# Attention unrolled, value products of two neighbouring units done together

**Profiler page.** How to read it: one execution, slowest core, us unless ns; L and a number is a source line. 1 busy time by engine, 2 the same in 40 slices (tenths; PEclk the granted TensorE clock), 3 DMA queues, 4 the chain that set the end, 5 groups by cost and what they waited for, 6 DMA issues and landing times. The chain is left out here.

```text
span 1283.5 us, 23308 instructions
## 1 busy us (share of the span) xinstructions
PE 1106.5 (86%) x7511; PEld 888.7 (69%) x7512; DVE 715.9 (56%) x1398; ACT 529.1 (41%) x1481; POOL 587.2 (46%) x866
## 2 busy tenths in 40 slices
PE   6887899999668999989998999876489888888883
PEld 5776678888546888878886888665376666666662
DVE  5975767652476788778886888556611111111110
ACT  4311222020366777767775777223322222222221
POOL 6430254353677566655564665200533444444442
PEclk9988899999798999999999999988599999999997
DMA  8332463339729464736564530689746676767674
GB/s 288 121 99 99 149 175 105 113 111 184 192 89 234 95 181 114 184 101 173 136 147 135 142 111 36 229 326 362 198 111 137 144 149 145 149 147 149 145 158 69
DMA packets 90935, 196.81 MB, mean 153 GB/s; under 512 B 8352, under 2 KB 49824, under 8 KB 89248
## 3 DMA queue, kind: packets, MB, share of 16 engines
q1 hardware_dynamic: 77312, 146.37, 39.6%
q0 software_dynamic: 13536, 49.29, 17.9%
HBM read 132.71 MB, written 62.91 MB: 152 GB/s over the span
## 5 line engine op out<-in xcount | busy, mean ns | idle before, releaser
L943 POOL TENSOR_SCALAR a_prob<-a_prob,a_inverse 128x256 f32<-128x256 f32 x512 | 242.0, 494 | 181.9 <-DVE a_inverse L959 181.7
L886 ACT ACTIVATE a_prob<-a_s,a_neg_max 128x256 f32<-128x256 f32 x512 | 236.1, 474 | 57.2 <-DVE a_neg_max L1045 57.1
L1580 PE MATMUL e_g<-gu,e_x_t 128*128 x752 | 154.8, 360 | 11.6 <-issue 9.0
L1580 PEld LDWEIGHTS e_g<-gu,e_x_t 128*128 128x128 f32 x752 | 140.5, 193 | 32.6 <-issue 32.2
L1045 DVE TENSOR_REDUCE a_neg_max<-a_s 128x4 f32<-128x1024 f32 x128 | 153.1, 1196 | 8.3 <-PE a_s L800 8.3
L812 PE MATMUL a_t<-ident,a_prob 128*128 128x128 f32 x1024 | 140.0, 282 | 19.4 <-POOL a_prob L943 19.3
L1542 POOL DMA_INDIRECT out<-e_y,e_token_now x47 | 75.5, 1605 | 164.1 <-DMA out<-e_y,e_token_now 146.5
L812 PEld LDWEIGHTS a_t<-ident,a_prob 128*128 128x128 f32 x1024 | 118.1, 144 | 23.7 <-POOL a_prob L943 22.6
L843 PE MATMUL a_o<-a_w_hi,a_c_hi 128*128 128x512 f32 x256 | 113.8, 444 | 3.8 <-DVE a_x L980 3.8
L1654 DVE COPY e_y<-e_y 128x512 f32<-128x512 f32 x47 | 32.5, 692 | 136.2 <-PE e_y L1596 132.6
L892 ACT COPY a_prob_t<-a_t 128x512 f32<-128x512 f32 x128 | 75.4, 589 | 80.2 <-PE a_t L812 79.9
(11 more groups left out here) (195 smaller groups left out, 2008.0 us busy)
## 6 DMA issues: line engine op xcount, KB each, us to landing
rounded<-q_scr SPq DMA_DIRECT2D x128, 256.0 KB, 5.4
gu<-gu SPq DMA_DIRECT2D x8, 1792.0 KB, 16.6
kv_raw<-ctx_t SPq DMA_DIRECT2D x16, 512.0 KB, 6.5
space<-x SPq DMA_DIRECT2D x16, 512.0 KB, 5.4
q_scr<-q_q_hi SPq DMA_DIRECT2D x32, 256.0 KB, 2.6
q_scr<-q_q_lo SPq DMA_DIRECT2D x32, 256.0 KB, 3.3
rounded<-k_scr SPq DMA_DIRECT2D x32, 256.0 KB, 8.0
a_x<-x SPq DMA_DIRECT2D x8, 1024.0 KB, 6.3
```

The costliest lines, as they stand in the source:

```text
L886: e = act.activation(prob[:, u % RING, r, :], ps_s[u % 2][:, r, :], ACT.Exp, bias=neg_max[:, u % RING, r:r + 1], accum_out=total[:, u % RI ...
L943: e = pool.tensor_scalar(prob[:, u % RING, r, :], prob[:, u % RING, r, :], inverse[:, u % RING, r:r + 1], 1.0, ALU.mult, ALU.mult)
L1580: mm = pe.matmul(ps_g[par][:].rearrange("p a b -> p (a b)"), x_t[par][:, k, :], gu[:, k, bass.ds(e * G, G)], start=k == 0, stop=k == KC - 1)
```

**Starting point.**

- median of 3 runs: 1282.06 us (1280.45 to 1284.21)
- span of the profiled execution: 1283.5 us
- a stretch in the attention loop, 560 to 660 us: TensorE busy: 96.26 us
- the same, VectorE, ScalarE, GpSimd busy: 80.02, 70.38, 57.63 us
- the same, granted TensorE clock: 0.98
- 310 to 470 us (batch 0 and the start of batch 1): TensorE waited for scaled probabilities of GpSimd: 17.7 us
- mean time of one value product (128x32 weights, 128 columns), pipelined: 283 ns

**Task.**

```python
q = q * cos + _rotate_half(q) * sin
k = k * cos + _rotate_half(k) * sin
k = jnp.repeat(k, N_REP, axis=1)
v = jnp.repeat(v, N_REP, axis=1)
scores = jnp.einsum('bhqd,bhkd->bhqk', q, k) * scale
probs = jax.nn.softmax(scores, axis=-1)
ctx = jnp.einsum('bhqk,bhkd->bhqd', probs, v)
ctx = ctx.transpose(0, 2, 1, 3).reshape(nb, q_len, N_HEADS * HEAD_DIM)
return jnp.einsum('bsf,fe->bse', ctx, Wo)
```

**Change tried.** The loop over batches is gone: all 128 units are written out, and every buffer number, address and count waited for is a constant. The value rows are read where the first stage left them, without copies. The value products of units n-4 and n-3 are done together in each even step n, and none in odd steps; for this the transposed probabilities have three buffers in place of two. The load of one block of gate/up weights waits for the last value product, where it waited for the last transpose. Each group of four units is taken out of PSUM in step n = 6, 10, ... as before. Engines no longer pass through counters that only marked a wait.

```diff
-        T_LAG, V_LAG = 2, 3
+        TOTAL = B * UNITS
+        T_LAG = 2
         RING = 4
+        TURNED = 3
...
-        v = [sb(f"v{i}", [P, QT, KVD]) for i in range(2)]
         prob = sb("prob", [P, RING, REP, S])
-        prob_t = sb("prob_t", [P, 2, QT, REP * P])
+        prob_t = sb("prob_t", [P, TURNED, QT, REP * P])
...
-        ident, v_all = keep["ident"], keep["v"]
+        ident, v = keep["ident"], keep["v"]
...
-        def batches(eng, one, last):
-
-
-            one(0, 0, 0)
-            one(1, 1, 1)
-            with eng.Fori(1, B // 2) as pair:
-                one(pair * 2, 0, 2)
-                one(pair * 2 + 1, 1, 2)
-            last()
+            return x if p == B - 1 else x1
+
+        def values_after(n):
+
+
+            return (n - 4, n - 3) if n % 2 == 0 and n >= 4 else ()
+
+        def groups_after(n):
+
+
+            return (n - 6) // GROUP if n >= 6 and (n - 6) % GROUP == 0 else None
+
+        LAST = TOTAL + 2
...
-                sp.wait_ge(t_ready, B * UNITS)
+                sp.wait_ge(pv_done, TOTAL)
                 load_gu(sp, io, keep, KC - 2)
...
+                def scores(n):
+                    b, u = n // UNITS, n % UNITS
                     g, t = u // QT, u % QT
-                    pe.wait_ge(exp_done, b * UNITS + u + 1)
+                    if n >= 2:
+                        pe.wait_ge(exp_done, n - 1)
                     if u == 0:
-                        pe.wait_ge(k_in[par], (b - par) * 32 + 64)
+                        pe.wait_ge(k_in[b % 2], (b // 2 + 1) * 64)
                     if u % (2 * QT) == 0:
                         pe.wait_ge(q_in[g // 2], (b + 1) * 64)
                     for r in range(REP):
-                        mm = pe.matmul(ps_s[u % 2][:, r, :], q[:, g, r, t * P:(t + 1) * P], k[par][:, g, :],
+                        mm = pe.matmul(ps_s[u % 2][:, r, :], q[:, g, r, t * P:(t + 1) * P], k[b % 2][:, g, :],
                                        start=True, stop=True)
                     mm.then_inc(s_ready, 1)
...
-                def value(b, par, u, before):
+                def values(n):
+                    b, u = n // UNITS, n % UNITS
                     g, t = u // QT, u % QT
-                    n = b * UNITS + u
-                    if u == 0:
-                        pe.wait_ge(v_copied, b + 1)
-                    if u % GROUP == 0 and (before or u):
-                        pe.wait_ge(c_raw_done, b * (UNITS // GROUP) + u // GROUP)
+                    if n % GROUP == 0 and n:
+                        pe.wait_ge(c_raw_done, n // GROUP)
                     pe.wait_ge(pt0_done, n + 1)
                     pe.wait_ge(pt1_done, n + 1)
                     for c in range(QT):
                         for r in range(REP):
                             mm = pe.matmul(ps_v[r * HD:(r + 1) * HD, g % 2, t * P:(t + 1) * P],
-                                           v[par][:, c, g * HD:(g + 1) * HD], prob_t[:, u % 2, c, r * P:(r + 1) * P],
+                                           v[:, b * QT + c, g * HD:(g + 1) * HD], prob_t[:, n % TURNED, c, r * P:(r + 1) * P],
                                            start=c == 0, stop=c == QT - 1, tile_position=(0, r * HD))
                     mm.then_inc(pv_done, 1)
...
-                def batch(b, par, before):
-                    for u in range(UNITS):
-                        scores(b, par, u)
-                        if u >= T_LAG:
-                            turn(b, u - T_LAG, before == 0 and u == T_LAG)
-                        elif before:
-                            turn(b - 1, u - T_LAG + UNITS)
-                        if u >= V_LAG:
-                            value(b, par, u - V_LAG, before)
-                        elif before:
-                            value(b - 1, 1 - par, u - V_LAG + UNITS, 1)
-                        if u >= O_FIRST and before:
-                            o = u - O_FIRST
-                            output(b - 1, 1 - par, o // O_STEPS, o % O_STEPS, before == 1)
-                        elif u < O_FIRST and before == 2:
-                            o = u - O_FIRST + UNITS
-                            output(b - 2, par, o // O_STEPS, o % O_STEPS, False)
-
-                def end():
-                    b, par = B - 1, (B - 1) % 2
-                    for u in range(UNITS, UNITS + V_LAG):
-                        if u - T_LAG < UNITS:
-                            turn(b, u - T_LAG)
-                        value(b, par, u - V_LAG, 1)
-                    for o in range(UNITS - O_FIRST, UNITS):
-                        output(b - 1, 1 - par, o // O_STEPS, o % O_STEPS, False)
-                    for o in range(UNITS):
-                        output(b, par, o // O_STEPS, o % O_STEPS, False)
-
-                batches(pe, batch, end)
+                for n in range(LAST + 1):
+                    if n < TOTAL:
+                        scores(n)
+                    if T_LAG <= n < TOTAL + T_LAG:
+                        turn(n - T_LAG)
+                    for one in values_after(n):
+                        values(one)
+                    if UNITS + O_FIRST <= n < TOTAL:
+                        output(n - UNITS - O_FIRST)
+                for i in range(TOTAL - UNITS - O_FIRST, TOTAL):
+                    output(i)
...
+                for n in range(LAST + 1):
+                    if T_LAG <= n < TOTAL + T_LAG:
+                        copy_t(n - T_LAG)
+                    if n < TOTAL:
+                        exps(n)
+                    if groups_after(n) is not None:
+                        split(groups_after(n))
...
-                def batch(b, par, before):
-                    if before == 2:
-                        dve.wait_ge(pv_done, (b - 1) * UNITS)
-                    dve.tensor_copy(v[par][:], v_all[:, bass.ds(b * QT, QT), :]).then_inc(v_copied, 1)
...
+                for n in range(LAST + 1):
+                    b, u = n // UNITS, n % UNITS
+                    if 1 <= n <= TOTAL:
+                        invert(n - 1)
+                    if n < TOTAL:
+                        dve.wait_ge(s_ready, n + 1)
+                        dve.tensor_reduce(neg_max[:, n % RING, :], ps_s[n % 2][:], AX.X, ALU.max,
                                           negate=True).then_inc(max_done, 1)
-                        if before and u < V_LAG:
-                            after(b - 1, u + UNITS)
-                        if u >= T_LAG:
-                            after(b, u, before == 0)
-                        if before == 0 and u % QT == QT - 1:
-                            split_wo(u // QT)
-
-                        if before == 2 and 0 <= u - O_FIRST < LN_PARTS:
+                    if T_LAG <= n < TOTAL + T_LAG:
+                        copy_t(n - T_LAG)
+                    if groups_after(n) is not None:
+                        take(groups_after(n))
...
```

More of the change, by code:

```diff
@@ L684, in attend_stage @@
         x1_out = [sem(f"x1_out{i}") for i in range(QT)]
-        stat_step, stats_seen, normal = sem("stat_step"), sem("stats_seen"), sem("normal")
+        stat_step, normal = sem("stat_step"), sem("normal")
         xn_out = keep["xn_out"]
         def normal_rows(p):
-            return x if isinstance(p, int) and p == B - 1 else x1
-        def batches(eng, one, last):
-            one(0, 0, 0)
-            one(1, 1, 1)
-            with eng.Fori(1, B // 2) as pair:
-                one(pair * 2, 0, 2)
-                one(pair * 2 + 1, 1, 2)
-            last()
+            return x if p == B - 1 else x1
[4 more added lines that the diff above has]
+        LAST = TOTAL + 2
         with nc.Block() as block:
@@ L731, in _ @@
                     sp.wait_ge(out, 32 * (NBLK * KC // 2 + 1))
-                def batch(b, par, before, last):
-                    if before == 0:
+                for b in range(B):
+                    if b == 0:
                         for c in range(QT, KC):
                             load_wo(c)
-                    if before == 1:
+                    if b == 1:
                         for i in range(2):
                             sp.wait_ge(w_lo_done[i], KC // 2)
-                        load_x(b - 1)
-                    if before == 2:
+                        load_x(0)
+                    if b >= 2:
                         store_x1(b - 2, 1)
                         load_x(b - 1)
-                    if before and not last:
+                    if 0 < b < B - 1:
                         sp.wait_ge(s_ready, b * UNITS)
-                        load_k(sp, keep, b + 1, 1 - par)
+                        load_k(sp, keep, b + 1, (b + 1) % 2)
                     for g in range(NKV):
-                        if not last and g % 2 == 1:
+                        if b < B - 1 and g % 2 == 1:
                             sp.wait_ge(s_ready, b * UNITS + (g + 1) * QT)
                             load_q(sp, keep, b + 1, g // 2)
-                        if g == 2 and before == 2:
+                        if g == 2 and b >= 2:
```

(220 more changed lines are left out.)

4 lines of the change are left out of this document (1 added, 3 removed).

**Outcome.** New time over old: 0.985, so faster.

The changed kernel takes 1263.76 us (median of 4 runs, 1262.24 to 1265.96) beside 1283.13 us of the kernel before on the same chip: a ratio of 0.985 (95% interval 0.983 to 0.986), 19.4 us less. The gain of 1.5% is clear of the spread of the runs, but small.

The account below looks back on a forecast made before the run. The prediction took TensorE to bound the attention once output products have joined. Savings of 17 us from switches and 7 us from unrolling, 24 us, less 3 us for softmax chain delays, gave 1261 us, range 1250 to 1272.

Parts of the forecast that it names:

- TensorE bounds the attention before the change: Attention, once output products have joined: TensorE's units start 3.50 us apart and nothing stands between them.
- Half of the switches into and out of the quarter-width value products go: TensorE's value products: pairing two units saves about 0.3 us a pair, 17 us over 112 units in seven batches.
- Unrolling saves two idle times of 3.7 us: Batch loop: without two steps back to its start, each leaving TensorE idle for 3.7 us, 7 us are saved.
- Delays in the softmax chain eat 3 us of the sum: VectorE maximum, ScalarE exponentials, VectorE reciprocal turn in 3.29 us; residual additions and layer-norm steps delay them, taking off 3 us.
- The copies of value rows lie off the path: Copies on VectorE, 0.7 us each: lie off the path.
- The later load of one gate/up block stays off the path: Load of one gate/up weight block: expected to stay off the path although it comes later.
- strongest way to the other side: Paired value products make probabilities or copies late, 0.3 us per pair of steps, and straight code stalls like the loop: 1287 us.

**Why the prediction was right in its sum, and wrong in two of its terms.**

The forecast was 1261 us from 1282 us, with 1250 to 1272 as its range; the kernel took 1263.76 us beside 1283.13 us. (The further kernels named below ran on another chip, where the kernel before took 1274.62 us; the changed kernel would take 1255.2 us there, an estimate by its ratio of 0.985.) The forecast gave 0.93 to "faster". The whole interval of the ratio lies below 1, but the gain is 1.5%, and the forecast's own was 1.6%: if only 2% and more is to count as faster, both are "same", to which it gave 0.04. It rested on six steps.

**TensorE bounds the attention before the change.** Right. In the unrolled kernel without the pairing, leaving out 9 us a batch of VectorE's work moved the time by 0.3 us (1263.31 to 1263.62 us), and a batch stayed at 56.3 us with TensorE busy for 56.3 us.

**Half of the switches into and out of the quarter-width value products go, about 0.3 us a pair of units, 17 us in seven batches.** Right as TensorE's own time, a little small: when nothing else holds it, a batch falls from 56.3 to 53.4 us, 0.36 us a pair, 20 us in seven batches; the times show 18.8 us (1263.62 us to 1244.86 us with the pairing, both without most of the layer norm's work). It comes from the value products (0.13 us), from the odd steps, where eight transposes take 0.79 us to the next start in place of 0.97 us, since no value products follow them, and from the output products there (about 0.05 us). The Trainium skill states in "TensorEngine Tiling (Array Packing)", section Key Properties, that changing the tiling mode drains TensorE; the trace agrees, with its weight load idle for 0.17 us ahead of each block of value products and for 0.20 us behind it. In a batch this idle time was 5.9 us without the pairing and 2.9 us with it, 3.0 us less, where the batch became 2.9 us shorter.

**Unrolling saves two idle times of 3.7 us, 7 us.** This term was too small: it is 11 us (10.7 us with the unrolling alone). The idle times were 3.74 and 3.89 us. Behind them TensorE was granted 0.60 of its clock for 3.4 us and 0.69 for 3.7 us, and lost another 1.8 and 2.0 us. The row of the idle time says nothing of that; the matmuls in the timeline right behind it do, or the granted clock of a narrow stretch. The Trainium skill states in "Runtime: NRT & Kernel Launch", section Instruction fetch mechanics, that a taken branch to code outside of what is fetched ahead stalls the engine. The trace agrees in so far as 3.7 us pass with "issue" as their only reason and none pass in the unrolled code. No run shows what fills the 3.7 us.

**Delays in the softmax chain eat 3 us of the sum.** The mechanism is right, the size is wrong: it ate about 12 us (in the traces, from the first maximum on VectorE to its last, one for each unit, the pairing brought 19.4 us without most of the layer norm's work, and 7.2 us with it). TensorE could do a batch in 53.4 us, and the changed kernel needs 55.3 us, 1.9 us more in nearly every bound batch. With the layer norm's statistics, first guess and Newton steps left out, the paired kernel fell from 1255.2 us (the estimate above) to 1244.86 us and its batches to 53.4 us. How the delay arises is seen in VectorE's timeline of the changed kernel:

```profile
514.51 1.19 DVE L983 TENSOR_REDUCE a_neg_max<-a_s 128x4 f32<-128x1024 f32 x1
515.62 0.68 DVE L915 COPY a_prob_t<-a_t 128x512 f32<-128x512 f32 x1
516.22 1.27 DVE L950 BATCH_NORM_STATS2 a_stats<-a_x 128x6 f32<-128x512 f32 x2
517.53 0.21 DVE L952 BATCH_NORM_AGGREGATE a_mean_var<-a_stats 128x2 f32<-128x12 f32 x1
...
518.39 0.18 DVE L911 RECIPROCAL a_inverse<-a_total 128x4 f32<-128x4 f32 x1
518.49 1.19 DVE L983 TENSOR_REDUCE a_neg_max<-a_s 128x4 f32<-128x1024 f32 x1
```

ScalarE's exponentials for this unit end at 517.67 us:

```profile
517.46 0.21 ACT L857 ACTIVATION_READ_ACCUMULATOR a_prob<-a_s,a_neg_max 128x1 f32 x1
```

The reciprocal could follow at once, but VectorE takes its work in order and still has the statistics and the first guess of the layer norm ahead of it; so it comes 0.7 us late and the next maximum follows after 3.98 us in place of 3.29 us. The scaled probabilities are late by as much, and TensorE's transposes stand still for them: 0.90 us from scores to transposes a unit later in place of 0.47 us. Hardly any of it can be made up for, as TensorE's mean step of 3.34 us leaves 0.05 us above the chain's 3.29 us. In half a batch of the changed kernel the distances of the eight maxima are 3.31, 3.98, 3.36, 3.78, 3.34, 3.29, 3.29 and 3.29 us. The 3.98 us hold the statistics. The 3.78 us hold a Newton step in which one VectorE instruction takes 1.22 us in place of 0.16 us, beside a subtraction of GpSimd; the reciprocal behind it is 0.5 us late and would have been on time without these 1.06 us. So by this trace somewhat more than half of the loss comes from the statistics, and most of the rest from that one instruction; no run separates them. The waits of TensorE that the profile lists (3.4 us in six batches) are only part of the loss: the rest is in longer distances, as when the transposes of an odd step take 1.08 us to the next start in place of 0.79 us.

In the kernel before the same delays were there (4.19 us between two maxima at the same place). At 3.51 us a step the chain had 0.22 us a unit to catch up, 3.5 us a batch, and where this was tried, in the unrolled kernel without the pairing, they cost nothing.

**The copies of value rows lie off the path.** Right for this kernel: with the copies and the marker counters put back into the unrolled, unpaired kernel it took 1263.93 us, without them 1263.31 us. What the copies would cost in the paired kernel was not tried: their two buffers and a third one of transposed probabilities do not fit into SBUF together beside this kernel's other buffers, so their removal is also what made the pairing possible.

**The later load of one gate/up block stays off the path.** Nothing speaks against it: behind the last maximum the profiled execution took 475.8 us, where the kernel before took 478.4 us. No run puts the earlier load back alone.

The forecast's strongest way to the other side did not come. The unrolled code shows no wait of TensorE on "issue" from 457 to 784 us, and with the layer norm's part left out the long and short steps of the pairing delayed nothing. Its price of 1287 us does not follow from its own terms either: losing the 17 us and the 7 us again gives the 1282 us of the kernel before.

The main cause of the measured gain is thus the loop's end, and the pairing comes second. The 19.4 us are 11 us from the loop that is gone (10.7 us with the unrolling alone) and 8 us from the pairing, which saved about 20 us on TensorE of which 12 us were lost to the delays of VectorE's chain. The forecast had 7 us and 14 us (17 less 3). It was 4 us too low for the loop, 3 us too low for the switches and 9 us too low for the delays. These errors nearly cancelled by luck, so the good sum is not evidence for its terms.

**What to carry to other kernels.**

When the bound engine gets faster, compare its new pace with the second bound's pace including every irregular step, not its pace in a quiet step: the slack that hid those steps is spent first. Price a pause of TensorE from the timeline behind it too, as the slower clock comes afterwards. And test a suspected next bound by making it lighter both with and without the change: here leaving out most of the layer norm's work gave 0 us without the pairing and 10 us with it.

**What the hardware showed.**

- A pause of 3.74 us of TensorE within otherwise steady work was followed by a granted clock of 0.60 over the next 3.4 us, and one of 3.89 us by 0.69 over 3.7 us, where it had been 1.00. In the unrolled kernels, without such a pause, it stays at 1.00 in every batch shown.
- The step from the end of the loop's body to its start took 3.7 and 3.9 us on TensorE. ScalarE and VectorE stood still meanwhile because they waited for it: in the first of the two VectorE's maximum waited 3.59 us for the scores, and ScalarE, idle from 570.7 to 576.1 us, for the transposes.
- A VectorE tensor_tensor on 128x1 elements, 0.16 us as a rule, took 1.22 us when GpSimd's subtraction on 128x512 ran beside it:

```profile
523.90 1.22 DVE L376 TENSOR_TENSOR a_work<-a_work,a_half 128x1 f32<-128x1 f32 x1
```

```profile
523.83 1.27 POOL L886 TENSOR_TENSOR a_c_lo<-a_c_raw,a_c_hi 128x512 fp32r<-128x512 f32 x1
```

In each of the traces before, after, unrolled alone and without the pairing, 13 of the 144 such steps of the Newton refinement took longer than 0.5 us, and all 13 lay beside such a subtraction. The Trainium skill states in "SBUF — State Buffer", section Who interferes with whom, that a VectorE instruction with two SBUF inputs contends with a GpSimd instruction that reads SBUF; the trace agrees, with 1.22 us for 0.16 us. The lighter kernels leave out both these steps and the statistics, so no run prices this contention by itself.
